# A fused two-layer Macaron kernel: P.V moved behind the scores, the transposition of the maxima behind the first maxima

**Trace summary.** One profiled execution on the slowest core, in us unless ns is written; L12 is line 12 of the kernel. 1 busy time (PEld: TensorE's weight loads), 2 busy tenths in 40 slices (PEclk: granted clock), 3 DMA queues, 4 the chain that ended last, 5 costly groups with the idle time before them and its releaser, 6 DMA issues. The chain is left out here.

```text
span 2832.6 us, 59116 instructions
## 1 busy us (share of the span) xinstructions
PE 2723.6 (96%) x18132; PEld 2248.0 (79%) x18132; DVE 1651.7 (58%) x2825; ACT 1620.3 (57%) x2000; POOL 1496.7 (53%) x1087
## 2 busy tenths in 40 slices
PE   7999999988999999999999999999999985799999
PEld 5878888766888888888888888888888873588887
DVE  7762222267676776776667766766667756622221
ACT  3431122165777887777777887777777870111221
POOL 2450000035777777777777777777777776600000
PEclk9999999989999999999999999999999997899999
DMA  3110000054333333333333333333333336400000
GB/s 130 56 56 19 15 15 15 13 207 124 75 77 78 78 73 79 77 73 75 78 77 74 78 77 77 74 77 75 75 77 77 79 84 217 144 1 15 15 15 16
DMA packets 117143, 200.82 MB, mean 71 GB/s; under 512 B 30561, under 2 KB 48993, under 8 KB 116706
## 3 DMA queue, kind: packets, MB, share of 16 engines
q1 hardware_dynamic: 108786, 184.67, 25.1%
q10 hardware_dynamic: 8304, 15.47, 1.6%
HBM read 89.92 MB, written 41.94 MB: 47 GB/s over the span
## 5 line engine op out<-in xcount | busy, mean ns | idle before, releaser
L1144 POOL TENSOR_TENSOR PL<-PB,PH 128x1024 f16<-128x1024 f32 x512 | 1089.5, 2147 | 410.4 <-ACT PH L1243 405.0
L1267 DVE TENSOR_REDUCE MXS<-psum 128x2 f32<-128x512 f32 x1024 | 657.8, 683 | 2.5 <-PE psum L1168 2.2
L1243 ACT CAST PH<-PB 128x1024 f16<-128x1024 f32 x512 | 535.9, 1047 | 44.6 <-ACT PB L1240 0.4
L1240 ACT ACTIVATE PB<-psum 128x1024 f32<-128x1024 f32 x512 | 522.7, 1021 | 6.9 <-POOL PL L1144 0.7
L1228 PE MATMUL psum<-X,K 89*128 89x256 f32 x2048 | 502.7, 284 | 0.0
L1230 PE MATMUL psum<-X,K 128*128 128x256 f32 x2048 | 501.6, 283 | 0.0
L50 PE MATMUL psum<-XAH,WRH 128*128 128x512 f32 x1024 | 404.7, 395 | 1.7 <-DVE VREST L766 1.4
L51 PE MATMUL psum<-XAH,WRL 128*128 128x512 f32 x1024 | 405.5, 396 | 0.0
L52 PE MATMUL psum<-XAL,WRH 128*128 128x512 f32 x1024 | 403.3, 394 | 0.0
L1228 PEld LDWEIGHTS psum<-X,K 89*128 89x128 f32 x2048 | 392.4, 192 | 11.3 <-issue 0.4
L1230 PEld LDWEIGHTS psum<-X,K 128*128 128x128 f32 x2048 | 393.5, 192 | 9.8
(11 more groups left out here) (141 smaller groups left out, 4276.4 us busy)
## 6 DMA issues: line engine op xcount, KB each, us to landing
X<-X SPq DMA_DIRECT2D x256, 256.0 KB, 2.9
RAW<-in_ffw SPq DMA_DIRECT2D x44, 384.0 KB, 3.1
WRAW<-in_wrope SPq DMA_DIRECT2D x64, 256.0 KB, 3.2
att<-OSB SPq DMA_DIRECT2D x512, 32.0 KB, 1.6
exq<-X SPq DMA_DIRECT2D x16, 512.0 KB, 3.6
exk<-X SPq DMA_DIRECT2D x16, 512.0 KB, 4.0
K<-exk SPq DMA_DIRECT2D x256, 32.0 KB
X<-exq SPq DMA_DIRECT2D x512, 8.0 KB
```

Of the source, the lines that this page charges most:

```text
L1144: nc.gpsimd.tensor_tensor(PL[:, k % 2, half_at], PB[:, h, :], PH[:, k % 2, half_at], ALU.subtract).then_inc(m["p_low"], 1)
L1240: nc.scalar.activation(PB[:, h, :], ST[h], ACT.Exp, scale=SC).then_inc(m["exps"], 1)
L1243: nc.scalar.copy(PH[:, slot, 1024 * h:1024 * (h + 1)], PB[:, h, :]).then_inc(m["p_high"], 1)
L1267: nc.vector.tensor_reduce(MXS[:, (k - 1) % 2, 2 * j:2 * j + 2], MX[j % 2].rearrange("p (q n) -> p q n", q=2), AXX, ALU.max).then_inc(m["ma ...
```

**Timings so far.**

- median of 3 runs: 2835.47 us (2835.47 to 2835.57)
- profiled execution: 2834.37 us, span 2832.6 us
- mean granted clock of TensorE: 0.978
- TensorE matmuls (PE) busy: 2723.6 us, 96%
- TensorE weight loads (PEld) busy: 2248.0 us, 79%
- DVE busy: 1651.7 us, 58%
- ACT busy: 1620.3 us, 57%
- POOL busy: 1496.7 us, 53%

**Reference program.**

```python
def _L1_attn_ref(x, Wq_down, Wq_up, Wq_rope, Wkv_down, Wk_up, Wv_up, Wk_rope, Wo):
    ...
    c_q = x @ Wq_down
    c_kv = x @ Wkv_down
    q_c = (c_q @ Wq_up).reshape(b, s, N_HEADS, HEAD_DIM)
    q_r = (x @ Wq_rope).reshape(b, s, N_HEADS, ROPE)
    k_c = (c_kv @ Wk_up).reshape(b, s, N_HEADS, HEAD_DIM)
    v_c = (c_kv @ Wv_up).reshape(b, s, N_HEADS, HEAD_DIM)
    k_r = x @ Wk_rope
    scores = (jnp.einsum('bqhd,bkhd->bhqk', q_c, k_c) + jnp.einsum('bqhd,bkd->bhqk', q_r, k_r)) / scale
    attn = jax.nn.softmax(scores, axis=-1)
    out = jnp.einsum('bhqk,bkhd->bqhd', attn, v_c)
    return out.reshape(b, s, N_HEADS * HEAD_DIM) @ Wo

    ...
    x = x + 0.5 * _L0_ffn_ref(_layernorm(x, axis=-1), ...)
    x = x + _L0_attn_ref(_layernorm(x, axis=-1), ...)      # a masked linear layer
    x = x + 0.5 * _L0_ffn_ref(_layernorm(x, axis=-1), ...)
    x = x + 0.5 * _L1_ffn_ref(_layernorm(x, axis=-1), ...)
    x = x + _L1_attn_ref(_layernorm(x, axis=-1), ...)
    x = x + 0.5 * _L1_ffn_ref(_layernorm(x, axis=-1), ...)
```

**Modification.** In the step of TensorE, P.V moves to the front, right behind the full scores of the step before; maxima 0 and 1 follow, then the transposition, then the queries. In the step of DVE, the copy of P.V's result comes first, and the negation of the transposed maxima comes behind the first two reductions. The waits of the shared PSUM bank are renumbered: P.V waits for the negation of the step before, the transposition for the copy of this step's P.V.

```diff
--- before.py
+++ after.py
@@ -1179,26 +1179,12 @@ def pe_step
-            if active(i, k, 2):
-                wait_unit(pe, m["maxed"], i, k, 2, 4, 4)
-                wait_unit(pe, m["pv_out"], i, k, 6, 1, 1)
-                nc.tensor.transpose(TR, MXS[:, k % 2, :], ident[:, :]).then_inc(m["max_t"], 1)
-            if active(i, k, 1):
-                wait_unit(pe, m["q_high"], i, k, 1, 1, 1)
-                wait_dma(pe, ex_in, i, k, 1, 96)
-                maxima(0)
-                maxima(1)
-            if active(i, k, 0):
-                if tg == 0:
-                    pe.wait_ge(m["wr_low"], i * 2 + (w + 1))
-                wait_unit(pe, m["q_low"], i, k, 1, 1, 1)
-                queries((0, 1))
             if active(i, k, 5):
                 t5 = (k - 5) % G
                 wait_unit(pe, m["p_low"], i, k, 5, 2, 2)
                 wait_unit(pe, m["vst"], i, k, 5, 1, 1)
                 wait_unit(pe, m["pv_out"], i, k, 6, 1, 1)
-                wait_unit(pe, m["neg_max"], i, k, 2, 1, 1)
+                wait_unit(pe, m["neg_max"], i, k, 3, 1, 1)
                 for kt in range(2):
                     for half_p in (PH, PL):
                         for j in range(4):
@@ -1208,6 +1194,20 @@
                 last.then_inc(m["pv"], 1)
+            if active(i, k, 1):
+                wait_unit(pe, m["q_high"], i, k, 1, 1, 1)
+                wait_dma(pe, ex_in, i, k, 1, 96)
+                maxima(0)
+                maxima(1)
+            if active(i, k, 2):
+                wait_unit(pe, m["maxed"], i, k, 2, 4, 4)
+                wait_unit(pe, m["pv_out"], i, k, 5, 1, 1)
+                nc.tensor.transpose(TR, MXS[:, k % 2, :], ident[:, :]).then_inc(m["max_t"], 1)
+            if active(i, k, 0):
+                if tg == 0:
+                    pe.wait_ge(m["wr_low"], i * 2 + (w + 1))
+                wait_unit(pe, m["q_low"], i, k, 1, 1, 1)
+                queries((0, 1))
             if active(i, k, 1):
                 maxima(2)
                 maxima(3)
@@ -1256,11 +1256,6 @@ def dve_step
-            if active(i, k, 2):
-                wait_unit(dve, m["max_t"], i, k, 2, 1, 1)
-                wait_dma(dve, row_in, i, k, 4, 16)
-                nc.vector.tensor_scalar(NM[:, k % 2, :], TR, -1.0, LIFT, ALU.mult, ALU.add).then_inc(m["neg_max"], 1)
...
@@ -1268,14 +1263,19 @@
-            if active(i, k, 1):
-                wait_unit(dve, m["max_t"], i, k, 3, 1, 1)
-                reduces((0, 1))
             if active(i, k, 5):
                 wait_unit(dve, m["pv"], i, k, 5, 1, 1)
                 if active(i, k, 9):
                     dve.wait_ge(sums_out[(k - 5) % G // 2], i * (TURN // G * 64) + ((k - 9) // G + 1) * 64)
                 nc.vector.tensor_copy(OSB[:, (k - 5) % G, :], PVO).then_inc(m["pv_out"], 1)
+            if active(i, k, 1):
+                wait_unit(dve, m["max_t"], i, k, 3, 1, 1)
+                reduces((0, 1))
+            if active(i, k, 2):
+                wait_unit(dve, m["max_t"], i, k, 2, 1, 1)
+                wait_dma(dve, row_in, i, k, 4, 16)
+                nc.vector.tensor_scalar(NM[:, k % 2, :], TR, -1.0, LIFT, ALU.mult, ALU.add).then_inc(m["neg_max"], 1)
+
             if active(i, k, 1):
                 reduces((2, 3))
```

**Predicted.** TensorE was taken to bound the head loop, with its work unchanged and only waits moving. A transposition stall of 256 x 0.13 = 33 us was the only loss summed; forecast 2866 us, range 2835 to 2892.

**Effect.** Change in run time: +1.5%.

The changed kernel takes 2879.98 us (2878.28 to 2881.04, 6 runs) against 2836.07 us before on the same chip; the ratio is 1.0154, 95% interval 1.0141 to 1.0166. That is 43.9 us more, or 0.171 us for each of the 256 steps. The profiled execution has a span of 2878.4 us against 2832.6 us.

The account below looks back on a forecast made before the run.

Parts of the forecast that it names:

- The main cause: TensorE's transposition of the maxima shares a PSUM bank with P.V's result and waits for that step's copy, stalling every step.
- Its size in a plain step: Stall of TensorE at the transposition: 0.12 to 0.17 us per step, on the path since TensorE has no slack.
- The end of the copy: DVE's copy of P.V's result was to end 1.10 us after P.V's first weight load.
- Its signal: The copy's release was to reach TensorE at 1.15 to 1.20 us, with the transposition's weight load still to run.
- the sum's single term of one equal stall per step: Transposition's wait on TensorE, counted alike in all steps: 256 x 0.13 = 33 us.
- P.V's new place: P.V right behind the scores should not wait: GpSimd's low halves are done about 0.5 us ahead; otherwise 0.1 us a step.
- its change of matmul shape: Switch in and out of P.V on TensorE, paid once per step as before, now behind 256-column matmuls; counted as nothing.
- One reading: P.V on TensorE comes up about 3 us earlier in the step, where the scores end.
- The forecast's way to a faster kernel: Copy's release meets the transposition just in time, shorter matmuls ahead of P.V drain sooner: 0.03 us per step won, about 2828 us.
- The later maximum: The later negated maximum costs nothing, because its row is needed only a step later.

**Why the prediction was right, and what it left out.**

- **The main cause.** It forecast that the transposition of the maxima, moved to where it must wait for DVE's copy of the same step's P.V result, stalls TensorE in every step. That is what happens. With the transposition put behind the first half of the queries, and P.V and its copy left in their new places, the kernel took 2839.59 us, 0.13% above before, instead of 2879.98. With the order of the changed kernel and the copy cut to 128 of 256 columns in seven of eight steps, which leaves half of the attention's result stale, it took 2856.66 us. TensorE works in order and was busy without a gap, so nothing later in the step takes the stall up.

- **Its size in a plain step.** The estimate was 0.12 to 0.17 us of stall. The transposition's matmul started at 1.25 instead of 1.13 us behind P.V's start, 0.12 us late, and plain steps grew by 0.10 us, from 6.51 to 6.61. The end of the copy was right (1.09 us behind P.V's start, forecast 1.10). Its signal was forecast at 1.15 to 1.20, with the weight load still to run behind it; the load started at 1.21. Too much was laid on the load: before, it ran 0.10 us ahead of its matmul, and behind the stall the matmul started 0.03 to 0.04 us behind it. The wait can't simply be left out, as both results lie in the same bank and the transposed maxima share the first eight partitions with P.V's. The Trainium skill, "PSUM — Partial Sum Buffer", section "PSUM bank collisions raise a hardware error", says that TensorE writing and VectorE accessing the same bank and the same group of 32 partitions at one time is an error, even at different columns; no run here shows that.

- **What the sum lacked.** The forecast added 256 x 0.13 = 33 us; measured were 256 x 0.171 = 43.9. (33 us on top of 2835.47 would be 2868.8 us; the 2866 that was given lies a little below, and no reason is given for that.) The step that was too small is the sum's single term of one equal stall per step. That equal part measured 256 x 0.10 = 25.6 us, less than forecast; two parts that the forecast did not have made up 18.6 us. So part of the nearness of 2866 to 2879.98 is luck: one term was too large and two were missing.

- **The second wait.** In every fourth step the first query also waits for the split rope weights, and behind a stalled transposition this second wait took a further 0.20 us: 64 x 0.20 = 12.8 us of the steps' growth. The weights had been ready for 20 us: GpSimd finished them at 1404.57 us, and the query's weight load came at 1424.99. With this wait placed ahead of P.V the gap vanished, and the kernel took 2871.07 us. The Trainium skill, "Perfetto Trace Analysis", section "Identifying Dependency Chains", says that an instruction that waits for several engines may have separate semaphore instructions put in front of it. The trace agrees: in such a step a register instruction and a semaphore instruction of 51 ns start between the transposition and the first query's weight load (1424.8 and 1424.9 us), in a plain step no semaphore instruction does.

- **The late copy.** In two of eight steps the copy itself starts 0.09 us later, and the transposition with it: 64 x 0.09 = 5.8 us. The kernel before has the same late copies, where nothing waited for them. The three terms make 44 us, measured 43.9.

- **P.V's new place.** It forecast that P.V would not wait for GpSimd and that its change of matmul shape costs the same behind the scores as behind the queries. Both held: P.V starts 0.21 us behind the last score matmul, where two score matmuls are 0.12 us apart, so the switch costs 0.09 us; behind a query matmul it was 0.33 against a spacing of 0.23, or 0.10. The Trainium skill, "TensorEngine Tiling (Array Packing)", section "Key Properties", says that changing the tiling mode drains TensorE; the trace agrees with a gap of that size. One reading was off without harm: P.V comes about 2 us earlier in the step, not 3 (before, the next one would have started at 1502.89 + 6.51 = 1509.40 us, and the scores end at 1507.33). The forecast's way to a faster kernel, shorter matmuls that drain sooner, gave nothing.

- **The later maximum.** It forecast that the later negation of the maxima is harmless. It held: with the transposition moved later still, behind half of the queries, the steps were 6.50 or 6.51 us.

**What to carry to other kernels.**

When two results share a PSUM bank, the distance in TensorE's work from the one to the other must cover the read-out of the first. Here 0.67 us to the copy's start, 0.42 us of copy and 0.12 us to the release put the second one's weight load at 1.21 us and its matmul at 1.25 us, where the work in between was done at 1.13. In these runs some 1.4 us more of other matmuls between them, or a read-out that is 0.13 us shorter, hid it wholly. And a wait whose data has long been there cost nothing where its instructions ran under other matmuls, but 0.20 us right behind an instruction that stalled: put such waits ahead of a long stretch of matmuls.

**What the runs showed that was not expected.**

- A second wait right behind a stalled instruction cost 0.20 us though its data was ready; and with the maxima behind the stalled transposition the gap to the first of them was 0.30 us instead of 0.03. In both gaps the trace shows register and semaphore instructions of TensorE's queue. Only the first gap was taken away by a run.
- The transposition's weight load came 0.12 us behind the copy's end with the full copy, in every step of the loop. A semaphore instruction of 51 ns stands in that time (at 1411.5 us in the step shown, where the copy ends at 1411.41 and the load starts at 1411.53).
- In two of the eight steps of a turn of the loop DVE's copy starts 0.76 or 0.77 instead of 0.67 us behind P.V's start, before the change as well. In just these steps of the loop DVE has a register instruction right ahead of the copy. It belongs to the copy's second wait, the one for the store of an earlier result:

```profile
L1269 DVEq EVENT_SEMAPHORE  x193: 21/21/21, 715.1 to 2374.0; - x193
L1269 DVEq FUSED_REGOPS  x30: 46/46/53, 702.7 to 2252.3; - x30
L1269 DVEq ALU_OP  x30: 40/40/40, 709.7 to 2259.2; - x30
```

In the other steps the line has a semaphore instruction that runs while DVE still waits for P.V. So the late copies fit the same pattern, an instruction of a wait between a release and the work behind it; no run took it away.
